# Feed-forward 1's head: three nets' gelus and two more LN1 tiles turned on TensorE, other LN1 turns behind x, LN1's root on GpSimd

### What does this kernel compute?

```python
def coupling_net(h):                       # 1024 -> 1024 -> 512 -> 256 -> 1
    h = gelu(h @ w1 + b1); h = gelu(h @ w2 + b2); h = gelu(h @ w3 + b3)
    return sigmoid(h @ w4 + b4)
def ffn(x):                                # all weights are shared by both calls
    gf = global_net(x.mean(axis=1, keepdims=True))     # 1024 -> 512 -> 256 -> 1
    out = x
    for _ in range(3):
        tf = coupling_net(out)
        coupling = 0.1 + adaptive_range * (0.7 * gf + 0.3 * tf - 0.5) * 2.0
        out = out + coupling * twist(out)  # twist permutes and negates quarters
    return out
x = x + 0.5 * ffn(layernorm(x))            # feed-forward 1: the change is in its head
x = x + attention(layernorm(x))            # 16 heads, low-rank terms
x = x + 0.5 * ffn(layernorm(x))            # feed-forward 2
```

### What does the change do?

The gelus of nets (0,0), (1,0) and (2,0) are turned by TensorE (`th`) into one PSUM bank pair and evicted by ScalarE (`he`), and so are LN1's tiles 6 and 7 (`tp`, `xe`). The DMA transposes of tiles 8 to 15 stand first in SP's list, with tile 12 ahead. LN1's variance root moves from VectorE (Newton steps) to GpSimd (`pow`), between the loads of x, two tiles at a time. The lists of all engines are put in a new order, with 15 matmuls whose output nothing reads (`warm`). Of LN1's buffers `xn` and `xnp` change places.

```diff
+TURNED = {"f1": ((0, 0), (1, 0), (2, 0), LAST), "f2": (LAST,)}
 def tensor_order(f):
-        yield from [("tp", 0), ("tp", 1), *uv(0, 0, 1, 2, 3, 4, 5), ("tp", 2), ("gs", 0), ("gs", 1), ("gs", 2),
-                    ("tp", 3), *uv(1, 0, 1), ("gs", 3), ("tp", 4), *uv(1, 2, 3), ("gs", 4), ("tp", 5),
-                    *uv(1, 4, 5), ("gs", 5)]
-        yield from net(0, 0, (uv(2, 0), uv(2, 1), [("gs", 6), ("gs", 7), *uv(2, 2)]))
-        yield from [*uv(2, 3), ("gs", 8), ("gs", 9)]
-        yield from net(1, 0, (uv(2, 4), uv(2, 5), [("gs", 10), ("gs", 11)]))
-        yield from [*(("gs", t) for t in range(12, 16)), ("gc",)]
+        yield from [("tp", 0), ("tp", 1), *uv(0, 0, 1, 2, 3, 4, 5), ("th", 0, 0, 0), ("warm", 4, 3072), ("th", 0, 0, 1),
+                    ("warm", 6, 3072), ("tp", 2), ("gs", 0), ("gs", 1), ("gs", 2), ("tp", 3), ("gs", 3), *uv(1, 0, 1),
+                    ("tp", 4), *uv(1, 2), ("gs", 4), ("tp", 5), *uv(1, 3), ("gs", 5), *uv(1, 4, 5), *uv(2, 0),
+                    ("th", 1, 0, 0), *uv(2, 1), ("th", 1, 0, 1)]
+        yield from net(0, 0, ([*uv(2, 2), ("gs", 6), ("gs", 7)], uv(2, 3), []))
+        yield from [("tp", 6), *uv(2, 4), ("tp", 7), *uv(2, 5)]
+        yield from net(1, 0, ([("gs", 8), ("gs", 9)], [("gs", 10), ("gs", 11)], []))
+        yield from [("th", 2, 0, 0), ("gs", 12), ("th", 2, 0, 1), ("gs", 13), ("warm", WARM_LAST, 3072), ("gs", 14), ("gs", 15),
+                    ("gc",)]
         yield from net(2, 0, (uv(3, 0), uv(3, 1), uv(3, 2)))
...
 def scalar_order(f):
+        yield from [("ap", 0), ("xe", 0), ("ap", 1), ("xe", 1), ("v", 0, 0), ("v", 0, 1), ("g", 0, 0, 0), ("he", 0, 0, 0),
+                    ("g", 0, 0, 1), ("he", 0, 0, 1), ("ap", 2), ("xe", 2), ("ap", 3), ("xe", 3), ("ap", 4), ("v", 1, 0),
+                    ("xe", 4), ("v", 1, 1), ("ap", 5), ("xe", 5), ("g", 1, 0, 0), ("g", 1, 0, 1), ("he", 1, 0, 0),
+                    ("v", 2, 0), ("he", 1, 0, 1), ("v", 2, 1), ("ap", 6), ("ap", 7)]
+        yield from net(0, 0)
+        yield from [("xe", 6), ("g", 2, 0, 0), ("xe", 7), ("g", 2, 0, 1), ("ap", 8), ("ap", 9)]
+        yield from net(1, 0, ([("ap", 10)], [("ap", 11)], [("he", 2, 0, 0), ("ap", 12), ("he", 2, 0, 1), ("ap", 13)]))
+        yield from [("ap", 14), ("ap", 15)]
         yield "gc",
...
 def vector_order(f):
+        yield from [("st", 0), ("st", 1), ("pn", 0), ("xs", 0, 0), ("xs", 0, 1), ("pn", 1), ("u", 0, 0), ("st", 2),
+                    ("u", 0, 1), ("y", 0, 0), ("st", 3), ("y", 0, 1), ("st", 4), ("st", 5), ("xs", 1, 0), ("xs", 1, 1),
+                    ("u", 1, 0), ("u", 1, 1), ("y", 1, 0), ("y", 1, 1), ("xs", 2, 0), ("xs", 2, 1), ("st", 6), ("st", 7),
+                    ("u", 2, 0), ("u", 2, 1), ("st", 8), ("y", 2, 0), ("st", 9), ("y", 2, 1), ("xs", 3, 0), ("xs", 3, 1),
+                    *(("st", t) for t in range(10, NT)), ("gm",), ("gc",), ("z", 0, 1), ("z", 1, 1),
...
 def sync_order(f):
-        yield from [("h", 0, 0, 0), ("h", 0, 0, 1), ("h", 1, 0, 0), ("h", 1, 0, 1), ("xt", 6), ("xt", 7), ("xt", 8),
-                    ("xt", 9), ("xt", 10), ("xt", 11), ("h", 2, 0, 0), ("h", 2, 0, 1), *(("xt", t) for t in range(12, 16)),
+        yield from [*(("xt", t) for t in (12, 10, 11, 8, 9, 13, 14, 15)),
                     ("h", 0, 1, 0), ("h", 0, 1, 1), ("h", 1, 1, 0), ("h", 1, 1, 1), ("h", 3, 0, 0), ("h", 3, 0, 1),
...
-    NTP = 6
+    NTP = 8
...
-    def pool_rstd(pool, s):
+    def pool_rstd(pool, ln, s):
         t = 2 * s
-        both = mv2[:].rearrange("p (t two) -> p t two", two=2)[:, t:t + 2, :]
+        mean_var, rstd, neg = (mv, rs, nmr) if ln == "f1" else (mv2, rs2, nmr2)
+        both = mean_var[:].rearrange("p (t two) -> p t two", two=2)[:, t:t + 2, :]
         pool.drain()
-        pool.wait_ge(sem("n2mv"), s + 1)
+        pool.wait_ge(sem(ln + "mv"), t + 2 if ln == "f1" else s + 1)
         pool.tensor_scalar(pv, both[:, :, 1], 1.0, 1e-5, ALU.mult, ALU.add)
         pool.drain()
-        pool.tensor_tensor(rs2[:, t:t + 2], pv, root, ALU.pow)
+        pool.tensor_tensor(rstd[:, t:t + 2], pv, root, ALU.pow)
...
+            pool_rstd(pool, "f1", 0)
             load_xp(pool, 6)
             load_xp(pool, 7)
             load_global_weights(pool, "f1")
-            for t in range(8, 16):
-                load_xp(pool, t)
+            for s in range(1, NSL):
+                pool_rstd(pool, "f1", s)
+                if s < 5:
+                    load_xp(pool, 2 * s + 6)
+                    load_xp(pool, 2 * s + 7)
```

More of the change, by code:

```diff
@@ L51 @@
 LAST = (NSL - 1, 2)
+WARM_LAST = 5
+TURNED = {"f1": ((0, 0), (1, 0), (2, 0), LAST), "f2": (LAST,)}
 def net(s, c, fill=((), (), ())):
@@ L120, in tensor_turn @@
     if LAST in nets:
-        yield from [("th", 0), ("th", 1)]
+        yield from [("th", *LAST, 0), ("th", *LAST, 1)]
     if f == "f2" and t >= NSL:
@@ L184, in scalar_turn @@
     if (t - 3, 2) == LAST:
-        yield from [("he", 0), ("he", 1)]
+        yield from [("he", *LAST, 0), ("he", *LAST, 1)]
         if f == "f1":
@@ L260, in vector_order @@
     if f == "f1":
-        yield from [("st", 0), ("st", 1), ("rs", 0), ("pn", 0), ("xs", 0, 0), ("xs", 0, 1), ("pn", 1), ("st", 2), ("st", 3),
[5 rows of a table removed]
+        yield from [("st", 0), ("st", 1), ("pn", 0), ("xs", 0, 0), ("xs", 0, 1), ("pn", 1), ("u", 0, 0), ("st", 2),
[3 rows of a table added]
+                    *(("st", t) for t in range(10, NT)), ("gm",), ("gc",), ("z", 0, 1), ("z", 1, 1),
                     ("u", 3, 0), ("u", 3, 1), ("y", 3, 0), ("z", 0, 2), ("y", 3, 1), ("z", 2, 1), ("xs", 4, 0),
@@ L322 @@
 NETS = {f: list(NET[f]) for f in ST}
+TURN = {(f, *x): n for n, (f, x) in enumerate((f, x) for f in ST for x in TURNED[f])}
 def build_program():
@@ L454, in build_program @@
     xn = [kb("xn%d" % i, [128, D], BF16, 194 + 2 * i) for i in range(3)]
-    xnp = xn + [kb("xnp%d" % i, [128, D], BF16, 132 + 2 * i) for i in range(3)] + [
+    xnp = [kb("xnp%d" % i, [128, D], BF16, 132 + 2 * i) for i in range(3)] + xn + [
         kb("xnq%d" % i, [128, D], BF16, 162 + 2 * i) for i in range(4)]
@@ L520, in wait_xt, with loads_hT, wait_turned, hp_bank @@
             eng.wait_ge(sem("xT%d" % t), 16 * (LNO[stage] - (t < NTP)))
+    def loads_hT(f, k):
+        return sum(n % 4 == k % 4 and n <= k for x, n in NET[f].items() if x not in TURNED[f])
     def wait_hT(eng, f, k, i):
-        before = sum(n % 4 == k % 4 for x, n in NET["f1"].items() if x != LAST) if f == "f2" else 0
-        eng.wait_ge(sem("hT%d%d" % (k % 4, i)), 16 * (before + k // 4 + 1))
+        before = loads_hT("f1", 3 * NSL - 4 + k % 4) if f == "f2" else 0
+        eng.wait_ge(sem("hT%d%d" % (k % 4, i)), 16 * (before + loads_hT(f, k)))
+    def wait_turned(eng, f, k, i):
+        x = NETS[f][k]
+        if x in TURNED[f]:
+            eng.wait_ge(sem("hp"), 2 * TURN[(f, *x)] + i + 1)
+        else:
+            wait_hT(eng, f, k, i)
+    def hp_bank(x, i):
+        return HPB + D * i if x == LAST else HPB
     def load_global_weights(eng, f):
@@ L558, in pe_ffn @@
                     pe.wait_ge(sem("ident"), 1)
+                if t == 2:
+                    pe.wait_ge(sem("he"), 2)
                 if t >= 2:
                     pe.wait_ge(sem("xe"), t)
+                if t == 6:
+                    pe.wait_ge(sem("f1h2"), 4)
                 for c in range(CH):
@@ L607, in pe_ffn @@
                 n, o = of
+                w = wcn1["f1"][0] if f == "f1" else wcn2
                 if o == 0:
                     pe.wait_ge(sem("f2vd"), NT)
+                if f == "f1" and n == WARM_LAST:
+                    pe.wait_ge(sem("f1h3"), 4)
+                    pe.wait_ge(sem("f1th"), 2)
                 for _ in range(n):
-                    pe.matmul(PS[0:128, o:o + 512], wcn2[:, 0:128], wcn2[:, 0:512], start=True, stop=True)
+                    pe.matmul(PS[0:128, o:o + 512], w[:, 0:128], w[:, 0:512], start=True, stop=True)
             elif what == "th":
[L613 to L617, removed]
+                *x, i = of
+                x = tuple(x)
+                k = NET[f][x]
+                pe.wait_ge(sem(f + "h%d" % i), GEL[f][i][x])
+                if x == LAST:
+                    pe.wait_ge(sem(f + "h2"), 4 * k)
+                    pe.wait_ge(sem(f + "th"), k)
+                else:
+                    pe.wait_ge(sem("xe"), (1, 6, 8)[k])
+                    if k == 2:
+                        pe.wait_ge(sem("f1h2"), 4 * k)
+                    if k or i:
+                        pe.wait_ge(sem("he"), 2 * k + i)
                 for c in range(CH):
-                    o = HPB + D * i + c * TL
+                    o = hp_bank(x, i) + c * TL
                     mm = pe.matmul(PS[0:128, o:o + TL], hb[f][2 * (k % 2) + i][:, c * 128:(c + 1) * 128], ident[:],
@@ L628, in pe_ffn @@
                         pe.wait_ge(sem("w23"), 32)
-                        pe.wait_ge(sem("xe"), NTP)
+                        pe.wait_ge(sem("he"), 4)
                     else:
```

(42 more changed lines are left out.)

### What does the profiler show before the change?

How to read it: one execution, slowest core, us unless ns; L and a number is a source line. 1 busy time by engine, 2 the same in 40 slices (tenths; PEclk the granted TensorE clock), 3 DMA queues, 4 the chain that set the end, 5 groups by cost and what they waited for, 6 DMA issues and landing times.

```text
span 1366.0 us, 22995 instructions; the slowest of 8 cores (1357.6 to 1366.0 us)
## 1 busy us (share of the span) xinstructions
PE 1175.0 (86%) x7682; PEld 548.5 (40%) x7682; DVE 786.0 (58%) x1366; ACT 899.0 (66%) x1161; POOL 127.4 (9%) x157
## 2 busy tenths in 40 slices
PE   3578778888898999888899999999998979799984
PEld 1245545544343443222223323333332335566663
DVE  5664879846204201255556666666765674588884
ACT  2454456554334132999999999999998824566654
POOL 3100011112101000000100000000000200001101
PEclk9778989989899999999999999999999999999997
DMA  9995368987803000300101131113110356355843
GB/s 189 199 134 120 78 139 140 154 139 110 184 0 62 1 0 4 152 1 1 47 12 44 44 55 59 40 40 56 54 41 23 89 98 145 72 124 131 179 109 123
DMA packets 178273, 115.85 MB, mean 85 GB/s; under 512 B 144096, under 2 KB 158176, under 8 KB 177648
## 3 DMA queue, kind: packets, MB, share of 16 engines
q1 hardware_dynamic: 152016, 58.23, 22.8%
q0 software_dynamic: 26144, 56.15, 17.9%
HBM read 68.79 MB, written 25.17 MB: 69 GB/s over the span
## 4 chain that ended last, share of the span: by engine, by line
PE 46%; ACT 23%; issue 10%; DMA 7%; DVE 6%; DVEq 4%; SPq 2%; POOL 0%; ACTq 0%; POOLq 0%
ACT PT L1425 19%; PE PS L642 9%; PE PS L1176 8%; PE PS L603 5%; DMA f1hT<-f1hb 5%; PE PS L1373 4%; PE PS L1189 4%; PE PS L1334 4%; PE PS L1392 4%; PE PS L653 2%; PE PS L1400 2%; DMA f1xl<-xs 2%; SPq L1072 2%; DMA f2hT<-f2hb 1%; PE PS L1201 1%
## 5 line engine op out<-in xcount | busy, mean ns | idle before, releaser
L1425 ACT ACTIVATE PT<-PS,biasP 128x1024 bf16<-128x1024 f32 x512 | 520.3, 1160 | 19.3 <-PE PS L1373 19.3
L1373 PE MATMUL PS<-Q,K 64*128 64x512 bf16 x1024 | 201.1, 383 | 45.2 <-ACT PT L1425 39.9
L1392 PE MATMUL PS<-PT,vals 128*64 128x512 bf16 x1024 | 209.0, 405 | 0.6 <-ACT PT L1425 0.6
L1373 PEld LDWEIGHTS PS<-Q,K 64*128 64x128 bf16 x1024 | 57.6, 92 | 178.3 <-issue 178.1
L642 PE MATMUL PS<-f1hT,wcn 128*128 128x256 bf16 x768 | 102.5, 299 | 20.6 <-DMA f1hT<-f1hb 17.8
L1436 DVE RECIPROCAL rec<-rec 64x512 f32<-64x512 f32 x32 | 107.0, 3345 | 3.3 <-issue 0.4
L1392 PEld LDWEIGHTS PS<-PT,vals 128*64 128x64 bf16 x1024 | 56.1, 106 | 117.4 <-issue 117.4
L1400 PE MATMUL PS<-PT,ones_c 128*32 128x512 bf16 x1024 | 102.6, 391 | 0.0
L642 PEld LDWEIGHTS PS<-f1hT,wcn 128*128 128x128 bf16 x768 | 80.5, 107 | 39.3 <-issue 22.6
L642 PE MATMUL PS<-f2hT,wcn 128*128 128x256 bf16 x768 | 91.1, 279 | 4.2 <-DMA f2hT<-f2hb 3.4
L1440 DVE TENSOR_TENSOR Q<-PS,rec 32x512 bf16<-32x512 f32 x128 | 87.9, 687 | 3.7
(11 more groups left out here) (240 smaller groups left out, 1623.5 us busy)
## 6 DMA issues: line engine op xcount, KB each, us to landing
f1xl<-xs POOLq DMA_DIRECT2D x22, 512.0 KB, 10.8
x1d<-f1xl POOLq DMA_DIRECT2D x16, 512.0 KB, 6.1
xr<-x1d SPq DMA_DIRECT2D x16, 512.0 KB, 3.5
x2d<-xr SPq DMA_DIRECT2D x16, 512.0 KB, 3.2
f2xl<-x2d POOLq DMA_DIRECT2D x16, 512.0 KB, 4.8
y<-f2xl POOLq DMA_DIRECT2D x16, 512.0 KB, 3.8
wpf<-Wpj SPq DMA_DIRECT2D x4, 1024.0 KB, 9.7
f1wcn<-cw POOLq DMA_DIRECT2D x2, 1024.0 KB, 17.4
```

Of the source, the lines that this page charges most:

```text
L1373: mm = pe.matmul(PS[0:128, s0 + 512 * h:s0 + 512 * h + QBL], KB[kt // 4][64 * h:64 * h + 64, ko:ko + 128], QB[qb][64 * h:64 * h + 64, p * ...
L1392: pe.matmul(PS[64 * h:64 * h + 64, o:o + QBL], vals[:, v:v + 64], PT[(g - 2) % 4][:, h * QBL:(h + 1) * QBL], start=(kt == 0), stop=(kt == ...
L1425: act.activation(PT[g % 4][:], PS[0:128, s0:s0 + 1024], AF.Exp, bias=biasP[:, p:p + 1], scale=0.125).then_inc(sem("t_exp"), 1)
```

### How long did it take before?

| what | before |
|---|---|
| time, median of 3 runs (range) | 1370.7 us (1367.8 to 1372.35) |
| profiled execution: time, span | 1367.6 us, 1366.0 us |
| PE, ACT, DVE, POOL busy | 1175.0, 899.0, 786.0, 127.4 us |
| 0 to 110 us: PE, DVE, ACT busy | 61.4, 66.9, 45.6 us |
| DMA share in 60:70, 90:100 us | 1.27, 0.34 |
| granted TensorE clock in 40:50, 90:100, 100:110 us | 0.51, 0.71, 0.50 |

### Did it help?

Slower: a run takes 2.6% more time than it did.

The change made the kernel slower: 1406.2 us median against 1370.7, a ratio of 1.0264 with a 95% interval of 1.0246 to 1.0283. One of its five runs, of 1471.07 us, fell in a slower state that runs of either kernel show now and then; the ratios here are of the fast runs. The profiled execution took 1406.2 us, and its span was 1404.7.

What follows compares the result with a forecast made beforehand. The prediction took the head to be bound by a relay of waits, not a full engine. Net (2,0) starting some 5 us earlier carries to the end: 1370.7 - 5.2, about 1365.5 us, range 1355 to 1373.

Steps and rivals of the forecast that it cites:

- where it still stands in the path: At the last tiles' column sum: VectorE loses eight roots of 2.84 us each; the last root, now on GpSimd, still gates.
- The gain of 3 to 6 us at the first net: Start of net (0,0): removing the 26.92 us transpose wait saves at most TensorE's 5.89 us idle time, estimated 3 to 6.
- The gain at the global net: At the last tiles' column sum: net (2,0), behind the global net, starts some 5 us earlier, between 1 and 12.
- the way to the other side that I had named: Late x tile loads and eight bunched DMA transposes delay global net and slice 4 some 6 us: 1376 us; slower 0.16.
- a shift of the head reaches the end: Behind net (2,0) the order stays, bound by TensorE, VectorE and, in attention, ScalarE, so some 5 us reach the end.

### Why was the prediction wrong?

I forecast 1365.5 us, 5.2 less; the kernel took 1406.2, 35.5 more. The main cause is a drain on GpSimd. Each root that moved there begins with one, it stands behind loads that GpSimd has just issued, and it ended only when these had landed: the first root came 30.86 us after the issue of w3 (a weight of the nets), when w3 had landed, though its statistics were there at 12.36, and all of feed-forward 1 started late. A drain alone, put behind the load of w3 in the kernel before, held GpSimd for 32.52 us. With semaphores in place of the drains, and the same operations in the same places, the ratio to the kernel before fell from 1.0264 to 1.0048.

The starts, in us, of the points that the head passes. The last three columns are the changed kernel with semaphores in place of the drains in LN1's roots, the changed kernel with these roots back on VectorE, and the kernel before with that one drain added:

| | before | after | semaphores for drains | roots on VectorE | before, one drain |
|---|---|---|---|---|---|
| first normalization | 15.81 | 41.99 | 14.01 | 16.56 | 15.58 |
| layer 2 of (0,0) | 69.33 | 93.78 | 70.03 | 71.16 | 64.50 |
| global net | 103.32 | 132.76 | 106.37 | 112.09 | 104.34 |
| layer 2 of (2,0) | 106.63 | 135.96 | 109.57 | 115.29 | 107.79 |
| layer 2 of (0,1) | 120.80 | 155.03 | 125.65 | 129.94 | 121.98 |
| ratio of times | 1 | 1.0264 | 1.0048 | 1.0095 | 1.0018 |

- The step that failed: I let the root move to GpSimd at the same price ("where it still stands in the path"), and put what its drains wait for at nothing: I asked only how long the root takes, not what stands ahead of it in GpSimd's list. The root itself is cheap there, 1.74 us from its first step to the end of its last (40.16 to 41.90), less than the 2.84 on VectorE. The drains cost 23.75 us up to layer 2 of (0,0) (93.78 - 70.03). Those of later roots added 2.64 us up to layer 2 of (2,0) (42.18 from one to the other, against 39.54 with semaphores); the root of tiles 10 and 11 started there at 115.64, 3.2 us behind its statistics, when the loads of tiles 14 and 15 had landed, which it has nothing to do with. The trace of the kernel before had such waits already, in LN2's roots on GpSimd, one of them of 11.23 us on its chain that ended last.
- Semaphores did the drains' work at no cost: a root took 1.74 us with drains and 1.74 with semaphores (12.18 to 13.92). The Trainium skill, GPSIMD Engine Reference, section Instruction dispatch, says that consecutive GpSimd instructions are no barrier between the engine's cores, and to wait on the producer's completion semaphore between them. The runs agree that such waits can take the drains' place.
- A rival for the late first root was a price that the first arithmetic on GpSimd pays for itself. The runs do not bear it out: with semaphores the first root started at 12.18 us, 0.18 behind its statistics, and took 1.74 us, and the second took 1.72 (38.06 to 39.78). The Trainium skill, GPSIMD Engine Reference, section Instruction dispatch, has a first call of freshly loaded code pay about 6 us. The trace shows no such time here.
- The gain of 3 to 6 us at the first net was not there. With the drains gone, layer 2 of (0,0) started at 70.03 us, against 69.33. The wait for the DMA transpose is out: the gelu of (0,0) was turned and evicted at 41.85 us. But U and V of slice 1 stand ahead of layer 2 of (0,0) in TensorE's list as before, and the new list adds two pieces of slice 2 and the turn of net (1,0), whose last eviction, ended at 69.69, that layer waited for. The forecast did not count what the list adds there; an earlier place for the layer was not tried. Nor did a gain there count where there was one: in the kernel before with one drain added, that layer started 4.83 us earlier and the global net came 1.02 later. There the column sum of the last tiles still waited 6.60 us for their normalization, as before.
- The gain at the global net was not there either, and here the way to the other side that I had named (last tiles and bunched transposes later, +6 us, 1376) was of the right size for the rest of the change: without the drains, 1.0048. That is in part luck, since the loads of the last tiles, which I had named first, were not the gate: without the drains the last root ended at 97.10 us, and its tiles' normalization started at 102.25, behind other work in ScalarE's list. Up to layer 2 of (0,1) 4.85 us are lost: 0.70 at the first net, 2.24 until (2,0), 1.91 until (0,1). The second term is the order of the lists there: with the normalizations and sums of the last tiles ahead of the turn and the evictions of (2,0), and without the five idle matmuls ahead of the last sums, the global net was at 103.07 again; these were moved together, so their shares are not known. The third is read from the trace as DMA transposes of x in the way of the gelus', slowed by loads of x; moving three of them behind the gelus' did not cure it (126.37), so this part stays open.
- That a shift of the head reaches the end held: layer 2 of (0,1) started 34.23 us later than before, and the median rose by 35.5.

### What carries over to other kernels?

When a computation moves to an engine that also issues transfers, look at what its fences wait for, not only at its own duration: a drain there can turn "my operands are ready" into "everything that I issued has landed". Order such an engine's steps by semaphores, or put arithmetic that others wait for ahead of long loads. In the profile such a wait mostly has no name: it stands as "issue" behind the last transfer, with the operands long there. Look for it in the kernel that you have before you add another.

### What did the runs show that was not expected?

A drain on GpSimd lasted until loads issued there had landed: to 40.16 us with w3 landed at 39.6, and, with no arithmetic behind it, to 41.84 with w3 landed at 40.9.

By the traces it waits for stores as well, and the kernel before already paid for that. There the same drains stand in LN2's roots, behind stores of x. Three of the eight roots started when their statistics came, the first at 168.81 us. Five did not: they came 1.5 to 13.5 us behind their statistics, and the profile names no releaser (GpSimd's waits, kernel before: engine and tile, releaser, us in total, times, longest):

```profile
POOL cols L1101 <- issue: 60.0, 5, 25.0
```

One of the five is on the chain that ended last (chain of the kernel before, then its timelines of GpSimd and VectorE):

```profile
258.38 11.23 issue
```

```profile
256.92 1.46 POOL L1112 DMA_DIRECT2D x1d<-f1xl  x2
269.75 0.45 POOL L1101 TENSOR_SCALAR cols<-mv 128x2 f32<-128x2 f32 x1 [11.38 <-issue]
```

```profile
258.91 0.21 DVE L820 BATCH_NORM_AGGREGATE mv<-st 128x2 f32<-128x12 f32 x1
```

The statistics ended at 259.12 us. The two stores landed 11.0 to 11.6 us after their issue, the second by about 269.2, and the root started at 269.75. The chains of the changed kernel (11.41 us from 289.81) and of that with semaphores in LN1's roots (10.21 from 264.10) show the like. So a wait of this kind could be read from the profile before the change. What semaphores in LN2's roots would give was not measured.
